# A one-hot ring of four groups of 16 columns in place of four groups of 8, with slot lists as bytes

## The diff under test

A group of the ring has 16 columns instead of 8, so a comparison is twice as wide and there are half as many. TensorE's counts run 6 units ahead of a round instead of 8, and VectorE has made 4 groups of 16 of the third pair before the rounds begin, where it had made 7 groups of 8. The two lists become bytes, and the values' ring moves into the room of the lists, as two pieces per buffer with a load each. Of the seven strips of the first pair of a round only the last one has room twice; it was the last two.

```diff
-CG = 8
+CG = 16
 NCG = P // CG
 RING = 4
 LEAD = 3
...
-AHEAD = 8
-OTHER_FROM = 5
+AHEAD = 6
+OTHER_FROM = 6
...
-        hi_list = sb(lists, "hi_list", [P, NPAIR, P], bf16)
+        hi_list = sb(lists, "hi_list", [P, NPAIR, P], u8)
...
-        lo_list = sb(lists, "lo_list", [P, NPAIR, P], bf16)
+        vring = [[None, None], [None, None]]
+        for i, k in ((1, 0), (1, 1), (0, 0)):
+            vring[i][k] = sb(lists, f"vring{i}{k}", [P, 2, 2 * VW], f16)
+        sb(lists, "next_kept", [P, 184], bf16)
+        lo_list = sb(lists, "lo_list", [P, NPAIR, P], u8)
+        vring[0][1] = sb(lists, "vring01", [P, 2, 2 * VW], f16)
...
-        sb(ph2, "xt2_kept", [P, 256], f32)
         turned_first(0)
-        vring = [sb(ph2, f"vring{i}", [P, QT, 2 * VW], f16) for i in range(2)]
...
             def load_values(q, par, tiles):
-                sp.dma_start(vring[par][:, 0:tiles, :], v_rows[:, bass.ds(QT * q, tiles), 0:2 * VW]).then_inc(v_in[par], 16)
+                for k in range(-(-tiles // 2)):
+                    n = min(2, tiles - 2 * k)
+                    sp.dma_start(vring[par][k][:, 0:n, :], v_rows[:, bass.ds(QT * q + 2 * k, n), 0:2 * VW]).then_inc(v_in[par], 16)
...
             def scale_values(q, par, tiles):
-                act.wait_ge(v_in[par], (q - par) * 8 + 16)
+                act.wait_ge(v_in[par], (q - par) * 16 + 16 * -(-tiles // 2))
                 for tile in range(tiles):
-                    last = act.activation(vring[par][:, tile, :], vring[par][:, tile, :], ACT.Copy, scale=p2_fold[:, bass.ds(QT * q + tile, 1)])
+                    rows = vring[par][tile // 2][:, tile % 2, :]
+                    last = act.activation(rows, rows, ACT.Copy, scale=p2_fold[:, bass.ds(QT * q + tile, 1)])
...
-                                             vring[par][:, tile, half * VW:(half + 1) * VW],
+                                             vring[par][tile // 2][:, tile % 2, half * VW:(half + 1) * VW],
...
-            hot_ahead = HOT_OPS * (AHEAD * UC // CG + LEAD)
+            hot_ahead = HOT_OPS * (-(-AHEAD * UC // CG) + LEAD - 1)
```

More of the change, by code:

```diff
@@ L91, in program @@
     f32, bf16, f16 = mybir.dt.float32, mybir.dt.bfloat16, mybir.dt.float16
-    i32, u16, f32r = mybir.dt.int32, mybir.dt.uint16, mybir.dt.float32r
+    i32, u16, u8, f32r = mybir.dt.int32, mybir.dt.uint16, mybir.dt.uint8, mybir.dt.float32r
     ALU, ACT, AX = mybir.AluOpType, mybir.ActivationFunctionType, mybir.AxisListType
@@ L134, in program @@
         wide_hi = [sb(lists, f"wide_hi{i}", [P, P, SUB], bf16) for i in range(2)]
-        sb(lists, "lists_pad", [P, LISTS - WLO - WHI - 12 - 4 * P * SUB], bf16)
-        lo_list = sb(lists, "lo_list", [P, NPAIR, P], bf16)
+        vring = [[None, None], [None, None]]
[4 more added lines that the diff above has]
+        vring[0][1] = sb(lists, "vring01", [P, 2, 2 * VW], f16)
+        sb(lists, "lists_pad", [P, LISTS + NPAIR * P - WLO - WHI - 12 - 4 * P * SUB - 16 * VW - 184 - 48], bf16)
         psum = stack.enter_context(nc.psum_tensor("psum", [P, 8, 512], f32))
```

## What the kernel has to compute

```python
edge_index = jnp.stack([src, dst])
x = x + gnn(_layernorm(x), edge_index, ...)
x = x + ffn(_layernorm(x)[None], ...)[0]

def gnn(x, edge_index, W1, b1, W2, b2):
    row, col = edge_index
    neigh = x[col]
    w = sigmoid(relu(neigh @ W1 + b1) @ W2 + b2)
    num = segment_sum(neigh * w, row); den = segment_sum(w, row)
    return where(den > 0, num / maximum(den, 1e-12), 0.0)

def ffn(x, ...):
    w = softmax(mean(x, axis=0) @ Wr + br)
    h = relu(bn(einsum('bfd,edh->bfeh', x, W1) + b1))
    h = relu(bn(einsum('bfeh,ehk->bfek', h, W2) + b2))
    return einsum('bfed,fe->bfd', einsum('bfeh,ehd->bfed', h, Wo) + bo, w)
```

## Where the time went without the edit

| what | value |
|---|---|
| median of 3 runs | 1910.49 us |
| profiled execution | 1909.55 us, span 1907.6 us |
| busy: PE, DVE, ACT | 1673.7, 1309.9, 1136.1 us |
| span from 290 to 962 us: busy PE, DVE, ACT | 585.94, 518.65, 355.56 us of 672.00 |
| the same stretch: busy share of the DMA engines | 0.55 |

### Its profile

One profiled execution on the slowest core, in us unless ns is written; L12 is line 12 of the kernel. 1 busy time (PEld: TensorE's weight loads), 2 busy tenths in 40 slices (PEclk: granted clock), 3 DMA queues, 4 the chain that ended last, 5 costly groups with the idle time before them and its releaser, 6 DMA issues.

```text
span 1907.6 us, 36432 instructions
## 1 busy us (share of the span) xinstructions
PE 1673.7 (88%) x13554; PEld 1451.2 (76%) x13554; DVE 1309.9 (69%) x2669; ACT 1136.1 (60%) x2030; POOL 132.2 (7%) x127
## 2 busy tenths in 40 slices
PE   0664789889988988898897999999999999999998
PEld 0443577777777777777786999888888888888887
DVE  4967878777877877787758777775555555555554
ACT  5645755555555545555535777676666666666664
POOL 4675000000000000000011000000000000000000
PEclk9765599999999999999999999999999999999999
DMA  7554656455554646465472011100000000000000
GB/s 206 164 168 124 112 93 124 104 101 115 106 109 87 130 94 114 97 122 105 98 159 69 20 34 42 32 27 1 12 12 1 12 12 1 12 12 1 12 12 12
DMA packets 364925, 136.88 MB, mean 72 GB/s; under 512 B 322711, under 2 KB 360655, under 8 KB 364780
## 3 DMA queue, kind: packets, MB, share of 16 engines
q1 hardware_dynamic: 359180, 118.31, 28.7%
q0 software_dynamic: 5600, 16.44, 3.0%
HBM read 43.10 MB, written 12.92 MB: 29 GB/s over the span
## 4 chain that ended last, share of the span: by engine, by line
PE 75%; DVE 10%; issue 6%; POOL 3%; ACT 2%; DMA 2%; SPq 1%; DVEq 0%; ACTq 0%
PE psum L1071 26%; PE psum L989 25%; PE psum L1085 14%; PE psum L972 7%; DVE hot_hi L1415 3%; POOL win L607 2%; DMA x_sb<-in_x_dram 2%; DVE hot_lo L1415 1%; POOL blk_i L599 1%; DVE acc L1427 1%; DVE h_lo L1567 1%; PE psum L1011 1%; ACT counts L767 1%; DVE acc L1448 1%; ACT h_hi L849 1%
## 5 line engine op out<-in xcount | busy, mean ns | idle before, releaser
L767 ACT ACTIVATE counts<-psum 128x392 bf16<-128x392 f32 x800 | 380.2, 496 | 361.6 <-PE psum L972 356.4
L989 PE MATMUL psum<-vring,turned 128*128 128x258 f16 x4102 | 555.1, 274 | 6.5 <-DVE acc L1427 6.4
L1567 DVE TENSOR_TENSOR h_lo<-relu_out,h_hi 128x512 fp32r<-128x512 f32 (+1 forms) x416 | 272.5, 660 | 322.0 <-ACT h_hi L849 319.9
L847 ACT ACTIVATE relu_out<-psum,bn_cols 128x512 f32<-128x512 f32 (+1 forms) x416 | 314.9, 757 | 284.0 <-PE psum L1071 283.6
L989 PEld LDWEIGHTS psum<-vring,turned 128*128 128x128 bf16 x4102 | 379.1, 98 | 56.9 <-DVE acc L1427 5.1
L972 PE MATMUL psum<-hot_hi,hot_lo 128*128 128x98 bf16 x3200 | 259.6, 213 | 112.0 <-DVE hot_hi L1415 97.2
L1427 DVE TENSOR_TENSOR acc<-acc,psum 128x774 f32<-128x774 f32 (+1 forms) x221 | 204.7, 929 | 194.8 <-PE psum L989 193.5
L972 PEld LDWEIGHTS psum<-hot_hi,hot_lo 128*128 128x128 bf16 x3200 | 204.0, 100 | 164.9 <-DVE hot_hi L1415 141.3
L849 ACT ACTIVATE h_hi<-psum,bn_cols 128x512 fp32r<-128x512 f32 (+1 forms) x416 | 312.7, 752 | 0.0
L1415 DVE TENSOR_TENSOR hot_lo<-wide_lo,iota_lo 128x1024 bf16<-128x1024 bf16 x400 | 274.1, 685 | 3.7 <-PE psum L972 2.1
L1415 DVE TENSOR_TENSOR hot_hi<-wide_hi,iota_hi 128x800 bf16<-128x800 bf16 x400 | 227.7, 569 | 0.0
(11 more groups left out here) (172 smaller groups left out, 1748.4 us busy)
## 6 DMA issues: line engine op xcount, KB each, us to landing
values_scratch<-vs SPq DMA_DIRECT2D x7, 906.5 KB, 6.0
x_sb<-in_x_dram SPq DMA_DIRECT2D x7, 896.0 KB, 9.6
vring<-values_scratch SPq DMA_DIRECT2D x12, 516.0 KB, 3.7
xn<-in_x_dram SPq DMA_DIRECT2D x10, 512.0 KB, 3.8
out_dram<-acc SPq DMA_DIRECT2D x10, 512.0 KB, 3.1
turned<-counts SPq DMA_TRANSPOSE x293, 2.7
w_raw<-in_L_ffn_W_dram SPq DMA_DIRECT2D x16, 256.0 KB, 4.7
w_raw<-in_L_ffn_Wo_dram SPq DMA_DIRECT2D x8, 256.0 KB, 5.5
```

What stands on the lines that cost most here:

```text
L767: act.activation(counts[par][:, :, u * UC:(u + 1) * UC], src, ACT.Copy).then_inc(cnt_ps_free, 1)
L847: act.activation(relu_out[layer][m][:, 0:n * P], psum[:, 2 * layer + m, 0:n * P], ACT.Relu, bias=shift, scale=scale)
L989: last = pe.matmul(psum[:, 2 + SUM_N * ((slot + par) % 2) + r, 0:VW], turned_of(tile, par, first + r), vring[par][:, tile, half * VW:(half ...
L1567: dve.tensor_tensor(h[1][:, m, 0:n * P], relu_out[l][m][:, 0:n * P], h[0][:, m, 0:n * P].bitcast(f32), ALU.subtract).then_inc(h_ready[l], 1)
```

## A guess before measuring

The prediction took TensorE to set the pace in the sums, stopped by VectorE's late one-hot groups. Its terms, 1910.5 - 97 + 12 + 1, gave about 1826 us; with possible partial waits it predicted 1828 us, range 1808 to 1862.

## On the chip

New time over old: 0.9533, so faster.

The changed kernel takes 1820.81 us, the median of 4 runs (1819.7 to 1823.22), against 1910.2 us before (4 runs, 1909.58 to 1911.53). The ratio is 0.9533 with a 95% interval of 0.9516 to 0.9549. The time lies in the predicted range, 7 us under the predicted 1828 us.

The account below looks back on a forecast made before the run.

Parts of the forecast that it names:

- a lead of 10 units: At a round's start VectorE leads by 10 units, not 6; about four remain at the addition, ending most of 97.2 us.
- the double-sized comparison: VectorE's comparisons, twice as wide, save a little fixed time that is off the path; no size given.
- TensorE stops once in nearly every sum slot: In the stage of the sums TensorE waits for a one-hot group in nearly every slot, 1.36 us in the example.
- The term that was a little short: Most of TensorE's 97.2 us idle before counts, waiting for the comparison, should go; 97 us was subtracted.
- the scaling of the values on ScalarE: Hidden before, it may block count banks for about 1 us in each of 12 rounds; 12 us added.
- Waits for a transpose: 28 transposes, about 37 us of a round, still fit at some 57 us; no time was added.
- the larger first group: The larger first group of one-hot columns adds about 1 us.
- The forecast slow side: Transposes hold ScalarE's count copies and the sums over 8 us in each of 12 rounds: about 1920 us; slower 0.03.

## Afterwards

### Why the prediction was right

**The main cause.** The prediction said that TensorE stops for one-hot groups because VectorE's lead is too short behind each addition, and that a lead of 10 units would end most of these stops. That is what the runs show. The change made the kernel 89.4 us faster because VectorE makes its one-hot groups further ahead of TensorE: 10 count units instead of 6 at a round's start. VectorE works in order, and in each slot it waits for TensorE's sum and adds it before it makes new groups. With 6 units of lead TensorE ran out of groups just then, 93 times between 290 and 962 us. The proof is a kernel with the narrow groups of before in a ring of eight: it took 1818.41 us with the lead of 10 units and 1910.67 us with the lead of 6, with one line between them, and in the slower of the two the 93 stops with 86.1 us stood again, as before the change with 86.0 us.

**The width of a comparison is not the cause.** The prediction said that the double-sized comparison saves a little time off the path. With narrow groups and the long lead the kernel took 1818.41 us against 1820.81 us with the wide ones, though the rows of the comparisons add up to 61.6 us more (502.4 against 440.8). A part of each instruction doesn't grow with its size: a `hot_lo` of 1024 elements took 685 ns and one of 2048 took 1219 ns, so 534 ns belong to 1024 elements and 151 ns to the instruction. Not all of it is time that VectorE loses, since a comparison starts before the one in front has ended: behind a `hot_hi` of 800 elements the next started after 0.48 us, behind one of 1600 after 0.90 us, which leaves 0.06 us to the instruction. So VectorE's busy time on the page, in which an overlap counts once, differs by 1307.7 - 1281.5 = 26.2 us only. The Trainium skill ("VectorE: DVE Perf Modes", section "The TRN2 errata — SBUF-src ops pay a fixed extra latency per instruction") gives a measured fixed term of about 150 cycles for another operation, a copy of 2048 elements. At its 0.96 GHz that is an estimate of 156 ns, near the 151 ns of this trace. Its advice of larger tiles holds for VectorE's time, which wasn't what the end waited for here.

**How often TensorE stopped was misread, the total was not.** The prediction said that TensorE stops once in nearly every sum slot. The trace has 93 stops in 672 us, which are 10.2 rounds of 65.7 us, so about 9 in a round of 17 slots. In one round their idle time ranges from 0.29 to 1.36 us; three of them:

```profile
604.99 0.35 PE L972 MATMUL psum<-hot_hi,hot_lo 128*128 128x98 bf16 x4 [1.36 <-DVE hot_hi L1415]
...
609.92 0.53 PE L972 MATMUL psum<-hot_hi,hot_lo 128*128 128x98 bf16 x8 [0.47 <-DVE hot_hi L1415]
...
614.55 0.53 PE L972 MATMUL psum<-hot_hi,hot_lo 128*128 128x98 bf16 x8 [1.07 <-DVE hot_hi L1415]
```

The sum didn't suffer, because it took the page's 97.2 us for all stops and not a number of slots times one stop.

**The term that was a little short: what a stop costs.** The prediction took out 97 us, the idle time that ended with a comparison. Of 97.2 us, 4.9 were left in the changed kernel. But in the trace of the kernel before a stop costs more than its idle time. The timeline of one slot:

```profile
603.29 0.34 PE L972 MATMUL psum<-hot_hi,hot_lo 128*128 128x98 bf16 x4
```

The next count starts at 604.99 us, 1.70 us later, while the idle time given before it is 1.36 us (from 603.63 on). Without a stop, units back to back take about 0.18 us each from start to start: in the changed kernel two of them are followed by a sum 0.35 us after their start, though their row is 0.52 us long:

```profile
499.73 0.52 PE L978 MATMUL psum<-hot_hi,hot_lo 128*128 128x98 bf16 x8
...
500.08 1.06 PE L995 MATMUL psum<-vring,turned 128*128 128x258 f16 x8
```

So the stop cost 1.70 - 0.18 = 1.52 us, 0.16 us over its idle time: the end of a matmul is modelled, and it reaches over the start of the next one where they follow each other directly, but not where a stop lies between. For 93 stops that is about 15 us, an estimate, which the idle column doesn't hold; it shows as busy time instead. TensorE's busy time fell by 1673.7 - 1652.5 = 21.2 us with the same 13,554 matmuls, 3.7 of it before 240 us, where the rounds have hardly begun.

**What came back was near the forecast.** The prediction set 1 us in each of 12 rounds for the scaling of the values on ScalarE, which had been hidden. The timeline of the changed kernel has it:

```profile
499.43 2.56 ACT L787 ACTIVATE vring<-vring,p_fold 128x516 f16<-128x516 f16 x4
...
501.89 1.42 ACT L772 ACTIVATE counts<-psum 128x392 bf16<-128x392 f32 x3
...
502.42 0.35 PE L978 MATMUL psum<-hot_hi,hot_lo 128*128 128x98 bf16 x4 [1.28 <-ACT counts L772]
```

The four scalings hold ScalarE for 2.56 us, both banks of counts fill, and TensorE stands for 1.28 us; from 290 to 900 us that makes 14.4 us in 13 stops. Over the whole kernel such waits rose from 14.8 to 28.3 us, by 13.5 us against the 12 of the forecast. Waits for a transpose add 8.0 us over the kernel, which the prediction had put at nothing; they are small, since 28 transposes at about 1.3 us fit into a round of 57.5 us. For the larger first group it set 1 us: the first sum started at 230.0 us instead of 228.6 us, but no run separates what moved it. In all, TensorE's idle time for comparisons fell by 92.3 us and its busy time by 21.2 us, its waits for ScalarE's copies and for transposes rose by 13.5 and 8.0 us, and its other idle time by 2.7 us: 89.3 us, the whole difference of the two spans. The two terms that the prediction lacked, 21.2 and 8.0 us, partly cancel. So that the forecast came as near as 7 us is in part luck.

**The forecast slow side didn't come.** The kernel could have ended at about 1920 us if the transposes, with less double room, had held up the counts and sums. With the ring of before put back and the rest of the change kept, the kernel took 1910.38 us against 1909.16 us before, so this part of the change costs nothing that can be measured at the old pace. At the new pace it may hold the 8.0 us of waits for transposes; no run put the double room back beside the deep ring, so that stays open.

### What to carry to other kernels

Where one engine in order both produces for another engine and collects from it, measure its lead in the consumer's work between two collections, not its busy share: VectorE was busy for 77% of the stage (518.65 of 672 us) and still stopped TensorE about 9 times in a round of 17 slots. Room in a ring is worth nothing until the producer is told to run ahead into it. Coarser groups in a ring need more lead, not less: with a lead of 6 units the kernel took 1910.67 us with groups of 8 and 2330.97 us or more with groups of 16. When a column of idle times is turned into a forecast, compare starts of neighbouring instructions too, since a stop in a pipelined engine costs more than the idle time beside it.

### What the runs showed of the hardware

TensorE's granted clock fell where it stopped for about 2 us at a time. The trace is that of the kernel with wide groups and the short lead, in a run of 2374.57 us. The first row is its busy us of each engine from 290 to 1400 us, the others are two neighbouring stretches of 10 us; PEclk, the mean granted clock, stands third from the end:

```profile
290.00:1400.00 1110.00, 772.33 (x6751) 611.34 (x6752) 504.48 (x513) 364.20 (x751) 0.00 (x0) 0.83 0.32 66
...
680.00:690.00 10.00, 6.90 (x70) 5.50 (x68) 4.10 (x5) 3.26 (x7) 0.00 (x0) 0.92 0.00 0
690.00:700.00 10.00, 7.22 (x58) 5.68 (x59) 4.90 (x5) 2.42 (x6) 0.00 (x0) 0.76 0.25 56
```

What TensorE did there: a stop of 1.96 us before 685.30 us, 3.6 us of matmuls, another stop of 1.96 us, and then, within the next matmuls, the slower level:

```profile
685.30 0.35 PE L978 MATMUL psum<-hot_hi,hot_lo 128*128 128x98 bf16 x4 [1.96 <-DVE hot_hi L1421]
...
687.81 1.06 PE L995 MATMUL psum<-vring,turned 128*128 128x258 f16 x8
690.82 0.35 PE L978 MATMUL psum<-hot_hi,hot_lo 128*128 128x98 bf16 x4 [1.96 <-DVE hot_hi L1421]
...
692.29 1.92 PE L995 MATMUL psum<-vring,turned 128*128 128x258 f16 x8
```

The trace records only the two levels, 1.2 and 2.4 GHz (0.5 and 1), and the same eight matmuls took 1.06 or 1.92 us. The mean was 0.83 in the long stretch, in which TensorE was busy for 772.33 / 1110 = 70% of the time. In the kernel before, with stops of up to 1.4 us and 87% busy from 290 to 962 us (585.94 of 672), the clock stayed at 1.00. By the Trainium skill ("TensorE: Matmul & The Clock Gate", Part 1) the gate is set by how busy the array has been recently, and the two traces agree.

So a lead that is too short was paid twice. Against the changed kernel the trace has 382.2 - 33.3 = 348.9 us more idle time before the counts and 1860.8 - 1652.5 = 208.3 us more busy time, 557 us together beside a span that is 554.6 us longer. Not all of the busy time is the clock: a stop with 1.96 us of idle time, the one before 705.10 us, delayed the count by 2.13 us, so with 0.17 us for each of the 157 stops some 27 us of it, an estimate, belong to the stops. In the fastest run, at 2330.97 us, the mean clock of the span was 0.900 instead of 0.887; it has no trace, so its parts aren't known.
